# Graph attention layer on eight cores: VectorE sums x and scaled h0 for four rows at once, GpSimd adds them to seven row groups ahead of the last features

### What does this kernel compute?

```python
# x, h0 8192x256; adj 8192x8192 (0/1); h = relu(layernorm(x)); coe = sigmoid(temp)
e = leaky_relu(h @ a1 + (h @ a2).T, 0.2)
U = softmax(where(adj > 0, e, -9e15), axis=1)
rowsum = sum(U * 0.5 * U, axis=1)
feat = h * (1 - coe[2]) + U @ h - h * rowsum[:, None]      # both mixes of coe[2]
feat = soft_threshold(feat, 1e-6)
pu = U @ feat
odd = coe[0] * (feat - coe[3] * pu) + (1 - coe[0]) * h0
out = x + coe[1] * (pu + (feat - coe[3] * pu) * rowsum[:, None]) + (1 - coe[1]) * odd
```

### Which lines change?

VectorE gets two operations of 128x1024 f32, `sum_xh`, that replace x in the slot by x + k0 * h0: the first stands ahead of unpack 0, the second ahead of unpack 3. GpSimd's `add_rows` becomes one add for each row group instead of three operations. GpSimd runs it for seven groups ahead of the last `features`, and for the last one after the last `combine`; the loop over the mean terms follows.

```diff
         def xh_of(r):
-            return [xh[:, r // 4, i, r % 4 * UT:(r % 4 + 1) * UT, :] for i in range(2)]
+            return xh[:, r // 4, 0, r % 4 * UT:(r % 4 + 1) * UT, :]
...
+            def sum_xh(i):
+                dve.wait_ge(xh_in[i], 32)
+                dve.scalar_tensor_tensor(xh[:, i, 0, :, :], xh[:, i, 1, :, :], k0, xh[:, i, 0, :, :], ALU.mult, ALU.add)\
+                    .then_inc(S["xh_sum"], 1)
+
             placed = 0
+            sum_xh(0)
             for k in range(len(BATCHES)):
+                if k == 3:
+                    sum_xh(1)
...
             def add_rows(r):
-                row, tb = feat_own[:, r * UT:(r + 1) * UT, :], t2[:, 0:UT, :]
-                pool.wait_ge(xh_in[r // 4], 32)
-                add(pool.tensor_scalar(tb, xh_of(r)[1], k0, None, ALU.mult))
-                add(pool.tensor_tensor(row, row, tb, ALU.add))
-                add(pool.tensor_tensor(row, row, xh_of(r)[0], ALU.add))
+                row = feat_own[:, r * UT:(r + 1) * UT, :]
+                pool.wait_ge(S["xh_sum"], r // 4 + 1)
+                add(pool.tensor_tensor(row, row, xh_of(r), ALU.add))
...
                 if b == NB - 1:
-                    for r in range(GROUPS // 2):
+                    for r in range(GROUPS - 1):
                         add_rows(r)
                 features(b)
                 combine(pool, b - OB, "comb_chain")
+            add_rows(GROUPS - 1)
             for r in range(GROUPS):
-                if r >= GROUPS // 2:
-                    add_rows(r)
                 add_mean(r)
```

More of the change, by code:

```diff
@@ L320, in build_program @@
             post_chain post_done w2_done f_sum f_mean_done unpack_done step_done
-            taken_done added_done comb_chain v_comb_chain add_chain rows_done comb_done v_comb_done final_done v_final_done""".split()
+            taken_done added_done comb_chain v_comb_chain add_chain rows_done xh_sum comb_done v_comb_done final_done v_final_done""".split()
         S = {n: sem(n) for n in names}
```

### What does the profiler show before the change?

The page is one execution under the profiler, slowest core; times in us unless marked ns, Lnnn a source line. Parts: engine busy times, 40 slices in busy tenths (PEclk is TensorE's granted clock), DMA queues, the critical chain, the costliest instruction groups (busy, mean ns, idle before and its releaser), DMA issues.

```text
span 1007.7 us, 31204 instructions; the slowest of 8 cores (1001.6 to 1007.7 us)
## 1 busy us (share of the span) xinstructions
PE 810.0 (80%) x12525; PEld 795.1 (79%) x12525; DVE 837.2 (83%) x1300; ACT 767.7 (76%) x741; POOL 514.5 (51%) x634
## 2 busy tenths in 40 slices
PE   2974776758775776576859898999989999999996
PEld 1873766757765666576859898998989999999996
DVE  5999999888679867986798888979797979796768
ACT  3785998877787778777978989799898979791011
POOL 2450000692079006910584858577684848488774
PEclk9999999979888989799889999899999999999998
DMA  8997399999999999999999999999999999991000
GB/s 248 314 322 255 121 325 340 323 328 340 340 322 345 326 340 312 348 341 325 319 331 316 309 312 302 342 297 334 314 321 297 340 309 341 325 309 72 3 13 33
DMA packets 43430, 288.57 MB, mean 286 GB/s; under 512 B 5078, under 2 KB 6166, under 8 KB 9622
## 3 DMA queue, kind: packets, MB, share of 16 engines
q1 hardware_dynamic: 43286, 286.58, 85.8%
HBM read 284.43 MB, written 2.13 MB: 284 GB/s over the span
## 4 chain that ended last, share of the span: by engine, by line
PE 30%; DMA 25%; ACT 16%; DVE 16%; issue 10%; DVEq 0%; POOL 0%; SPq 0%; ACTq 0%; POOLq 0%
DMA adjb<-adj 24%; ACT edge L570 10%; PE acc L1051 8%; PE acc L1049 8%; PE acc L1023 7%; PE acc L1025 7%; ACT cmp L562 4%; DVE m L812 3%; DVE cmp L793 3%; DVE m L806 2%; DMA w<-x 1%; PE acc L996 1%; DVE um L729 1%; ACT w L607 1%; DVE edge L431 1%
## 5 line engine op out<-in xcount | busy, mean ns | idle before, releaser
L1049 PE MATMUL acc<-w,m 128*128 128x132 f16 x3520 | 458.5, 228 | 148.4 <-DVE m L812 136.2
L570 ACT ACTIVATE edge<-adjb 128x2048 uint8<-128x2048 f32 x248 | 466.4, 1912 | 75.8 <-DMA adjb<-adj 68.6
L1049 PEld LDWEIGHTS acc<-w,m 128*128 128x128 fp8e4 x3520 | 362.9, 103 | 159.8 <-issue 159.7
L1051 PE MATMUL acc<-w,m 128*128 128x132 f16 x3520 | 458.8, 231 | 0.0
L1051 PEld LDWEIGHTS acc<-w,m 128*128 128x128 fp8e4 x3520 | 354.0, 101 | 0.0
L793 DVE TENSOR_SCALAR cmp<-f1row,nodes 128x512 uint8<-128x512 f32 (+1 forms) x472 | 323.9, 723 | 0.4 <-DVE small L825 0.2
L806 DVE SCALAR_TENSOR_TENSOR m<-cmp,edge 128x1024 uint32<-128x1024 uint32 x110 | 144.6, 1314 | 111.2 <-ACT edge L570 95.2
L562 ACT ACTIVATE cmp<-f1row,nodes 128x512 uint8<-128x512 f32 (+1 forms) x296 | 222.1, 815 | 11.9 <-DVE m L806 10.7
L1161 POOL TENSOR_TENSOR sums<-sums,low 128x528 f32<-128x528 f32 (+1 forms) x12 | 20.5, 1709 | 342.2 <-ACT low L631 342.2
L812 DVE SCALAR_TENSOR_TENSOR m<-edge,m 128x1024 uint32<-128x1024 uint32 x110 | 149.7, 1361 | 0.0
L1025 PE MATMUL acc<-w,m 128*128 128x128 f16 x1184 | 136.1, 219 | 0.0
(11 more groups left out here) (213 smaller groups left out, 1231.8 us busy)
## 6 DMA issues: line engine op xcount, KB each, us to landing
adjb<-adj SPq DMA_DIRECT2D x248, 1024.0 KB, 13.0
w<-x SPq DMA_DIRECT2D x7, 1024.0 KB, 20.2
w<-adj SPq DMA_DIRECT2D x4, 1024.0 KB, 20.2
feat_own<-adj SPq DMA_DIRECT2D x2, 1024.0 KB, 28.1
pk<-adj SPq DMA_DIRECT2D x2, 1024.0 KB, 28.8
f1row<-f_scratch SPq DMA_DIRECT2D x4, 512.0 KB, 11.3
f1row<-f_scratch SPq DMA_DIRECT2D x8, 256.0 KB, 9.8
w<-x SPq DMA_DIRECT2D x2, 512.0 KB, 4.7
```

The source lines that it names most:

```text
L570: act.activation(edge[:, c % 2, i % 2 * (CH // 2):(i % 2 + 1) * (CH // 2)], half_of(i), ACT.Relu, scale=CLASS_SCALE).then_inc(S["edge_done ...
L1049: pe.matmul(acc[:, i, 0:2 * W], masks1[mask_slot(c)][:, cs].bitcast(F8), w1[:, j, 0, :], start=first, stop=False, skip_group_check=True)
L1051: last = pe.matmul(acc[:, i, 2 * W:4 * W], masks2[mask_slot(c)][:, cs].bitcast(F8), w1[:, j, 1, :], start=False, stop=final, skip_group_ch ...
```

### What were the times without the change?

| | before |
|---|---|
| median of 3 runs (lowest, highest) | 1009.98 us (1006.17, 1010.27) |
| profiled execution: its time, span of the slowest core | 1009.21 us, 1007.7 us |
| spans of the cores | 1001.6 to 1007.7 us |
| busy: PE, VectorE, ScalarE, GpSimd | 810.0, 837.2, 767.7, 514.5 us |
| last adjacency issue ends; loads of x and h0 issued | 893.3 us; 899.4 to 903.0 us |
| GpSimd L1220 (k0 * h0), 8 calls | 1271 ns each, 10.2 us |
| GpSimd L1221, L1222 (adds), 8 calls each | 760 and 728 ns each |
| GpSimd L1228, L1230 (mean term), 8 calls each | 687 and 750 ns each |
| VectorE L806 on 128x1024 uint32, mean | 1314 ns |

### Faster or slower?

Change in run time: -0.23%.

| | before | after |
|---|---|---|
| median of 19 runs each (lowest, highest) | 1008.31 us (1005.42, 1011.24) | 1005.76 us (1003.61, 1007.66) |
| profiled execution: time, span of the slowest core | 1009.21 us, 1007.7 us | 1007.13 us, 1005.6 us |
| busy: VectorE, GpSimd | 837.2, 514.5 us | 835.9, 500.4 us |
| tail: start of VectorE's reduction of `f_mean` to the end of its last operation, on each core | 39.30 to 39.34 us | 36.61 to 36.63 us |
| GpSimd's last operation ends, after that start | 29.3 us | 16.1 us |

The ratio of the times is 0.9977, 95% interval 0.9969 to 0.9984: 2.3 us less by the ratio, 2.55 us by the medians. The start of the last stage differs from core to core and from run to run by several microseconds, as the stream does, so two spans of single cores say little.

What follows compares the result with a forecast made beforehand. VectorE bounds the tail, ending at 1005.4 us; TensorE's 998.1 us plus 1.1 us take-out and 2.4 to 2.5 us finish allow 1001.7 us. Expected end 1002.4 us, 3.0 us saved: predicted time 1007 us, range 1002.5 to 1010.5 us.

Steps and rivals of the forecast that it cites:

- VectorE sets the end of the tail, TensorE is done 7 us earlier: Tail: VectorE finishes without a wait on GpSimd from about 968 us, ending at 1005.4 us; TensorE is done at 998.1 us.
- GpSimd's work there slows VectorE: Tail, until 995.4 us: four L426 operations take 1.57 us beside GpSimd, 0.87 us without; some 9 us of work would speed up.
- GpSimd falls silent near 982 us: Tail: with twelve GpSimd operations out and one added ahead of the mean terms, GpSimd stops near 982 us, not 995.4 us.
- The packed mean adds slow VectorE more up to 982 us: Part of the strongest way to slower, between 967 and 982 us: 1012 us; chance 0.06 for slower by over 0.5%.
- The other half of that way: Before the last features: the second VectorE sum holds GpSimd's seven adds beyond 932 us; part of the way to 1012 us.
- The sums on VectorE are free: Ahead of unpacks at 919 and 927 us: two sums of about 1.3 us each, before VectorE's own wait, cost little.
- Not all reaches the end; TensorE's last units cap the gain at 3.7 us, and the unit before the last pushes it, so 3.0 us: Tail's end: VectorE can't end before 1001.7 us; the unit before, ready about 1.8 us earlier, pushes the end to 1002.4 us.

### Why was the prediction right?

The main cause of the measured gain is that GpSimd's operations slow VectorE's while both run, and that the change ends GpSimd's work in the tail (the last stage, from VectorE's reduction of `f_mean` on) 13.2 us sooner. The kernel went from 1008.31 to 1005.76 us (ratio 0.9977, 0.9969 to 0.9984), and its tail, the same on all eight cores, from 39.3 to 36.6 us. With twelve idle GpSimd operations of the removed shapes put behind the last row, on which nothing waits, the tail was 39.45 us and the ratio 0.9999.

The slowing itself is seen between two rows of VectorE that stand in both kernels: the first weighted sums of unit 10 (L426) and the start of the finish of unit 12 (L421). The eight last units of the second hop are numbered 8 to 15. Before:

```profile
966.03 0.69 DVE L959 TENSOR_REDUCE f_mean<-acc 128x64 f32<-128x512 f32 x1 [4.84 <-PE acc L1084]
...
982.05 1.56 DVE L426 SCALAR_TENSOR_TENSOR edge<-sums,nodes,feat_own 128x64 f32<-128x64 f32 x4 [0.17 <-DVE sums L421]
...
995.56 0.68 DVE L421 TENSOR_TENSOR sums<-sums,low 128x512 f32<-128x512 f32 x1
```

Changed:

```profile
984.00 0.87 DVE L426 SCALAR_TENSOR_TENSOR edge<-sums,nodes,feat_own 128x64 f32<-128x64 f32 x4 [0.17 <-DVE sums L421]
...
991.50 0.69 DVE L421 TENSOR_TENSOR sums<-sums,low 128x512 f32<-128x512 f32 x1
```

Point by point. The measured 1005.76 us lies 1.2 us below the predicted 1007 us, inside the range. That is not because more was saved than forecast. The forecast saving was 3.0 us, and 1007 us is that much below 1009.98 us, the median of the three runs known at the time; over 19 runs the kernel before has a median of 1008.31 us, and the saving was 2.3 to 2.55 us.

- *VectorE sets the end of the tail, TensorE is done 7 us earlier.* Right: before, the last matmul ended at 998.1 us and VectorE at 1005.4 us without a wait for another engine from 968 us on.
- *GpSimd's work there slows VectorE.* Right. From the first weighted sum of unit 10's finish to the start of unit 12's finish, the same unpacks and finishes took 13.51 us beside GpSimd (982.05 to 995.56 us) and 7.50 us without it (984.00 to 991.50 us). The prediction called this stretch 9 us of work, 1.5 us too much.
- *GpSimd falls silent near 982 us.* Measured 982.87 us in the profiled run, 982.2 us on the time scale of the kernel before.
- *The packed mean adds slow VectorE more up to 982 us.* This stood as a way to slower, at 1012 us. It happened at small size: VectorE stood 1.25 us behind the kernel before at the finish of unit 10 (17.27 against 16.02 us after the reduction). The other half of that way, features held up, did not happen: GpSimd's seven adds ended at 930.98 us and it then waited 1.69 us for ScalarE.
- *The sums on VectorE are free.* Right: 1.28 and 1.27 us, and VectorE waited 5.47 us for TensorE after the second.
- *Not all reaches the end; TensorE's last units cap the gain at 3.7 us, and the unit before the last pushes it, so 3.0 us.* Right in kind, 0.3 us too much in size. At the finish of unit 12 VectorE was 4.8 us ahead of before (6.0 us gained since unit 10, less the 1.25 us lost ahead of it), and the end is 2.7 us ahead; some 2 us went into two new waits for ScalarE (0.80 and 1.05 us). The forecast had unit 14, the last but one, ready 1.8 us before the last matmul; ScalarE began to take it out 1.6 us before, and take-out, finish and the last finish behind it took 6.15 us, where the forecast's own terms (1.1 us and twice 2.4 to 2.5 us) come to 6.0 us.

That the cap is TensorE was shown from two sides. With GpSimd silent from the start of the tail (the mean terms left out), VectorE ran 6 us further ahead and waited 8.0 us in place of 1.85 us, and the tail was 36.6 us, that of the changed kernel. With three more adds left beside VectorE (the sums kept, the adds in their old place), no such wait was left and the tail was 36.6 us again. In all three kernels ScalarE began to take out unit 14 30.47 us after the reduction. So of the two halves of the change only one carries the gain: one add in place of three operations for each row group. The move alone, without the sums, made the kernel slower, 1011.56 us (ratio 1.0035, 1.0022 to 1.0048), as GpSimd came 9 us late to the last features.

The Trainium skill, in "SBUF — State Buffer", section "Who interferes with whom", says that a VectorE operation with two inputs in SBUF contends with a GpSimd operation that reads SBUF, that a `tensor_scalar` can contend through its two-port mode, and that whoever comes second is blocked until the other ends. The trace agrees that both kinds are slowed, four scalar-tensor-tensor operations from 0.87 us to between 1.22 and 1.82 us, three tensor-scalar ones of 128x512 from 1.09 us to 2.05 us. Whether one operation waits for the whole of the other was not measured here.

Open: the kernels with silent GpSimd and with the sums alone had ratios 0.0018 and 0.0015 below that of the changed kernel at the same tail, in five runs each, against 19 of the changed kernel. The intervals overlap. The spans averaged over all cores and runs are only 0.3 us apart (1000.9, 1001.0 and 1001.2 us), so most of it lies in how far the slowest core stands above the others. Whether the rest is more than chance was not tested.

### What carries over to other kernels?

When one of VectorE and GpSimd is on the path that ends last, count the other's operations beside it as a cost even if no semaphore joins them, and read that cost by comparing the same VectorE rows with GpSimd busy and silent. Then look for the next engine behind: here VectorE came 4.8 us ahead, met a floor set by TensorE's last units, and 2.7 us arrived. Cutting the slow helper's operations from three to one was worth all of it; moving them earlier brought nothing here, and harm where an engine waited for the helper.

### What did the runs show of the hardware?

- Sustained slowing: with GpSimd running 128x256 operations nearly back to back, a mixed run of VectorE operations took 1.8 times as long (13.51 against 7.50 us). The loss varies from one operation to the next: the 128x512 f32 add took, for instance, 0.68, 0.88, 1.10 or 1.22 us, three unpack operations 1.09, 1.48 or 2.04 us.
- GpSimd is slower too: in the kernel before, its 128x256 `k0 * h0` took 0.92 us at 928.08 us, while VectorE waited for TensorE, and 1.50 and 1.51 us at 921.12 and 924.60 us, beside VectorE's unpacks.
- Running together is enough: twelve operations on tiles that nobody used cost 2.8 us of tail.
- In five of the six kernels the tail repeats to 0.04 us on eight cores (with the adds moved and no sums on VectorE it spread from 41.0 to 43.3 us), while the times of whole runs of one kernel spread over some 4 to 6 us; a span anchored at an event inside the stage showed a change of 0.27% in a single profile.
